# Power tables grown on VectorE alone with a shared low half, and more places for the table loads of the convolution

**Trace summary.** One profiled execution on the slowest core, in us unless ns is written; L12 is line 12 of the kernel. 1 busy time (PEld: TensorE's weight loads), 2 busy tenths in 40 slices (PEclk: granted clock), 3 DMA queues, 4 the chain that ended last, 5 costly groups with the idle time before them and its releaser, 6 DMA issues. The chain is left out here.

```text
span 1831.0 us, 30949 instructions; the slowest of 8 cores (1813.2 to 1831.0 us)
## 1 busy us (share of the span) xinstructions
PE 1543.2 (84%) x11205; PEld 1189.5 (65%) x11205; DVE 1249.6 (68%) x3073; ACT 695.8 (38%) x1348; POOL 570.4 (31%) x838
## 2 busy tenths in 40 slices
PE   4998676377989898489999999999999996378797
PEld 3776555255666555367787777777777775266675
DVE  4787776848645440476666676667766766899995
ACT  5997665142323211433333333333333322122222
POOL 3545765100000000044443443444343443022313
PEclk9999887788999999789999999999999998698999
DMA  3223453546888899712355555545555540899991
GB/s 99 70 76 104 108 135 81 144 115 161 218 209 214 215 228 242 235 55 67 93 156 151 157 156 155 154 142 155 150 159 153 145 157 1 288 310 319 321 328 46
DMA packets 182680, 296.22 MB, mean 162 GB/s; under 512 B 18280, under 2 KB 95848, under 8 KB 180480
## 3 DMA queue, kind: packets, MB, share of 16 engines
q1 hardware_dynamic: 132464, 255.11, 49.1%
q10 hardware_dynamic: 48640, 33.75, 6.8%
q0 software_dynamic: 1424, 5.37, 1.2%
HBM read 258.14 MB, written 103.15 MB: 197 GB/s over the span
## 5 line engine op out<-in xcount | busy, mean ns | idle before, releaser
L1533 POOL TENSOR_TENSOR rstdc<-varc,minus_half 128x1 f32<-128x1 f32 x192 | 153.5, 799 | 774.1 <-DVE varc L1351 774.1
L69 PE MATMUL zp<-g_hi,gw_hi 128*128 128x512 f32 x512 | 205.8, 402 | 22.3 <-DVE gw_lo L1450 22.3
L69 PE MATMUL zp<-g_hi,gw_lo 128*128 128x512 f32 x512 | 201.4, 393 | 0.0
L69 PE MATMUL zp<-g_lo,gw_hi 128*128 128x512 f32 x512 | 200.5, 392 | 0.0
L1802 DVE SCALAR_TENSOR_TENSOR mixed<-expert,gate,mixed 128x1024 f32<-128x1024 f32 x112 | 167.1, 1492 | 9.3 <-DMA expert<-tw_d 1.7
L830 PE MATMUL yp<-taps,u 128*64 128x128 f32 x1024 | 141.4, 407 | 13.4 <-DMA taps<-kernel_d 12.8
L1293 ACT ACTIVATE hp<-hp,gate_bias 128x512 f32<-128x512 f32 x64 | 42.4, 662 | 252.0 <-PE hp L69 252.0
L963 DVE TENSOR_TENSOR scan_a<-scan_same,states 128x64 f32<-128x64 f32 x248 | 55.8, 225 | 110.5 <-ACT states L886 102.1
L69 PEld LDWEIGHTS zp<-g_hi,gw_hi 128*128 128x128 f32 x512 | 97.1, 190 | 41.4 <-DVE gw_lo L1450 22.5
L1269 ACT ACTIVATE work<-zp,half_bias 128x512 f32<-128x512 f32 x64 | 44.0, 688 | 195.2 <-PE zp L69 195.2
L1417 DVE SCALAR_TENSOR_TENSOR work<-work 128x512 f32<-128x512 f32 x64 | 44.2, 690 | 106.3 <-ACT work L1271 106.3
(11 more groups left out here) (272 smaller groups left out, 3944.6 us busy)
## 6 DMA issues: line engine op xcount, KB each, us to landing
expert<-tw_d SPq DMA_DIRECT2D x128, 512.0 KB, 8.3
tw_d<-in_TW1T SPq DMA_DIRECT2D x64, 512.0 KB, 11.1
tw_d<-in_TW2T SPq DMA_DIRECT2D x64, 512.0 KB, 12.2
pg_in<-powers_d SPq DMA_DIRECT2D x64, 256.0 KB, 4.7
taps<-kernel_d SPq DMA_DIRECT2D x32, 512.0 KB, 7.3
pg_out<-powers_d SPq DMA_DIRECT2D x128, 128.0 KB, 6.3
y_d<-y_s ACTq DMA_DIRECT2D x32, 512.0 KB, 9.1
y_t<-y_d SPq DMA_DIRECT2D x64, 256.0 KB, 11.9
```

The source lines that it names most:

```text
L69: done = nc.tensor.matmul(out_, a, b, start=(first and k == 0 and m == 0), stop=(last and k == pairs - 1 and m == 2))
L1533: nc.gpsimd.tensor_tensor(rstdc[:, which, i], varc[:, which, i], s.minus_half[:, :], ALU.pow).then_inc(root[which], 1)
```

**Starting point.**

- time of the profiled execution: 1832.81 us
- span of its slowest core: 1831.0 us
- busy over the span: PE, DVE, ACT, POOL: 84%, 68%, 38%, 31%
- VectorE's first power round starts: 147.28 us
- end of the last early round: 328.3 us
- barrier passed, convolution starts: 336.0 us
- first turn of a table pair on TensorE: 339.0 us
- first step of batch 0's scan (phase 0 done): 390.4 us
- last input product of phase 1: 438.7 us
- first output product (phase 2): 439.7 us

**Computes.**

```python
x_in = x @ in_W.T + in_b                     # x is the normalised input, 8192 x 512
dt = jnp.exp(log_dt)
A = (-jnp.exp(log_A_real) + 1j * A_imag).astype(jnp.complex64)   # 512 channels x 32 states
dtA = A * dt[:, None].astype(jnp.complex64)
K = jnp.exp(dtA[:, :, None] * jnp.arange(Lseq, dtype=jnp.float32))
Ceff = Cc * (jnp.exp(dtA) - 1.0) / A
k = 2.0 * jnp.einsum('hn,hnl->hl', Ceff, K).real
y = causal convolution of x_in with k        # through an FFT in the reference
```

**Patch.** The early rounds are now 12 and the late ones 4, all on VectorE; GpSimd grows no table. Two rounds share one low table of 16 groups: levels 0 to 4 are done once for both, at double width, in low_table (in the convolution in the memory of states), and each round copies its half of it and does levels 5 and 6. The early rounds are cut in 36 pieces, where there were 33. In the convolution, the pairs of phase 0 have six places (three of their own, three in the memory of batch 1's states), those of phase 1 eleven (three of their own, eight in the Toeplitz memory), and from phase 2 on three as before. The first load into the Toeplitz memory waits until the late rounds are saved, and its clearing for the Toeplitz tiles, and with it their first load, waits for the taps of phase 1. The rest of the diff, left out here, renames a slice, moves a small buffer and puts the zeros in another part of the same memory.

```diff
 GB = 8
-ROUNDS = G * 7 // 8 // GB
-LATE_ROUNDS = 3
+ROUNDS = G // GB
+LATE_ROUNDS = 4
+LOW = 5
 TOP = POW - 2
-PW_STEPS = 2 + 4 * TOP + 4
-
-
-def grow_round(nc, dve, t, step, base, slot, b, third):
-
-    pw, pw_tmp, top_tmp, w_pow, root_b = t
-    groups = ds(b * GB, GB)
-    if third == 0:
+LOW_STEPS, HIGH_STEPS = 2 + 4 * LOW, 1 + 4 * (TOP + 1 - LOW)
+PAIR_STEPS = LOW_STEPS + 2 * HIGH_STEPS
+PIECES = 6
...
+def steps_after(r):
+
+    return r // 2 * PAIR_STEPS + LOW_STEPS + (r % 2 + 1) * HIGH_STEPS
+
+
+def double(nc, dve, t, step, done, groups, k, low, high, beside):
+
+    w_pow, count = t[3], 2 ** k
+    size = low.shape[1]
+    wr, wi = (w_pow[:, m, k, groups].unsqueeze(2).unsqueeze(2).to_broadcast([P, size, 2, count]) for m in range(2))
+    dve.wait_ge(step, done)
+    nc.vector.tensor_tensor(beside, low, wi, ALU.mult).then_inc(step, 1)
+    nc.vector.tensor_tensor(high, low, wr, ALU.mult).then_inc(step, 1)
+    dve.wait_ge(step, done + 2)
+    nc.vector.tensor_tensor(high[:, :, 0], high[:, :, 0], beside[:, :, 1], ALU.subtract).then_inc(step, 1)
+    nc.vector.tensor_tensor(high[:, :, 1], high[:, :, 1], beside[:, :, 0], ALU.add).then_inc(step, 1)
+
+
+def grow_low(nc, dve, t, step, base, pair, levels):
+
+    pw_tmp, root_b, table = t[1], t[4], t[5]
+    groups = ds(pair * 2 * GB, 2 * GB)
+    wide = pw_tmp[:, :, :, :].rearrange("p g m j -> p (g m j)").rearrange("p (g m j) -> p g m j", g=2 * GB, m=2)
+    if levels[0] == 0:
+        dve.wait_ge(step, base)
         for m in range(2):
-            nc.vector.tensor_copy(pw[:, slot, :, m, 0:1], root_b[:, m, groups].unsqueeze(2)).then_inc(step, 1)
-    for k in (range(4), range(4, TOP), (TOP,))[third]:
+            nc.vector.tensor_copy(table[:, :, m, 0:1], root_b[:, m, groups].unsqueeze(2)).then_inc(step, 1)
+    for k in levels:
         n = 2 ** k
-        wr, wi = (w_pow[:, m, k, groups].unsqueeze(2).unsqueeze(2).to_broadcast([P, GB, 2, n]) for m in range(2))
-        low, high = pw[:, slot, :, :, 0:n], pw[:, slot, :, :, n:2 * n]
-        beside = pw_tmp[:, :, :, 0:n] if k < TOP else top_tmp
-
-        dve.wait_ge(step, base + 2 + 4 * k)
-        nc.vector.tensor_tensor(beside, low, wi, ALU.mult).then_inc(step, 1)
-        nc.vector.tensor_tensor(high, low, wr, ALU.mult).then_inc(step, 1)
-        dve.wait_ge(step, base + 4 + 4 * k)
-        nc.vector.tensor_tensor(high[:, :, 0], high[:, :, 0], beside[:, :, 1], ALU.subtract).then_inc(step, 1)
-        nc.vector.tensor_tensor(high[:, :, 1], high[:, :, 1], beside[:, :, 0], ALU.add).then_inc(step, 1)
+        double(nc, dve, t, step, base + 2 + 4 * k, groups, k, table[:, :, :, 0:n], table[:, :, :, n:2 * n],
+               wide[:, :, :, 0:n])
+
+
+def grow_high(nc, dve, t, step, base, slot, r, top):
+
+    pw, pw_tmp, top_tmp, table = t[0], t[1], t[2], t[5]
+    groups, n = ds(r * GB, GB), 2 ** LOW
+    done = base + LOW_STEPS + r % 2 * HIGH_STEPS
+    if not top:
+        dve.wait_ge(step, done)
+        nc.vector.tensor_copy(pw[:, slot, :, :, 0:n], table[:, r % 2 * GB:(r % 2 + 1) * GB]).then_inc(step, 1)
+    for k in (range(LOW, TOP), (TOP,))[top]:
+        n = 2 ** k
+        double(nc, dve, t, step, done + 1 + 4 * (k - LOW), groups, k, pw[:, slot, :, :, 0:n], pw[:, slot, :, :, n:2 * n],
+               pw_tmp[:, :, :, 0:n] if k < TOP else top_tmp)
...
-        GQ = 4
-        pq = sb("pq", [P, GQ, 2, P])
-        pq_tmp = s.pq_tmp
+        low_table = sb("low_table", [P, 2 * GB, 2, 2 ** LOW])
...
-        def powers(dve, b, third):
-
-            if third == 0 and b >= 2:
-                dve.wait_ge(pw_saved[b % 2], 16 * (b // 2))
-            grow_round(nc, dve, (pw, pw_tmp, top_tmp[:, :, :, :], w_pow, root_b), pw_step, b * PW_STEPS, b % 2, b, third)
-
-        def pool_powers(pool, b, part):
-
-            groups = ds(b * GQ + POOL_FIRST, GQ)
-
-            count = [2 + 6 * n for n in (0, 3, 5)] + [2 + 6 * 6 + 3]
-            count = [0 if part == 0 else count[part]]
-
-            def link(ins):
-
-                count[0] += 1
-                ins.then_inc(pq_step, 1)
-                pool.wait_ge(pq_step, b * (2 + 6 * (POW - 1)) + count[0])
-                hold(pool, pool_passed)
-
-            if part == 0:
-
-                if b >= 1:
-                    pool.wait_ge(pq_saved, 16 * b)
-                    hold(pool, pool_passed)
-                for m in range(2):
...
-            for k, parts in (((0, "ri"), (1, "ri"), (2, "ri")), ((3, "ri"), (4, "ri")), ((5, "ri"), (6, "r")),
-                             ((6, "i"),))[part]:
-                n = 2 ** k
-                wr, wi = (w_pow[:, m, k, groups].unsqueeze(2).to_broadcast([P, GQ, n]) for m in range(2))
-                re, im, t = pq[:, :, 0, 0:n], pq[:, :, 1, 0:n], pq_tmp[:, :, 0:n]
-                for which in parts:
-                    high = pq[:, :, "ri".index(which), n:2 * n]
-                    a, c, sign = (wr, wi, ALU.subtract) if which == "r" else (wi, wr, ALU.add)
-                    link(nc.gpsimd.tensor_tensor(high, re, a, ALU.mult))
-                    link(nc.gpsimd.tensor_tensor(t, im, c, ALU.mult))
-                    link(nc.gpsimd.tensor_tensor(high, high, t, sign))
-            if part == 3:
-                save_powers(pool, s, groups, pq[:, :, :, :], pq_saved)
+        growing = (pw, pw_tmp, top_tmp[:, :, :, :], w_pow, root_b, low_table[:, :, :, :])
+
+        def powers(dve, n):
+
+            pair, piece = divmod(n, PIECES)
+            base = pair * PAIR_STEPS
+            if piece < 2:
+                grow_low(nc, dve, growing, pw_step, base, pair, (range(3), range(3, LOW))[piece])
+            else:
+                r, top = pair * 2 + (piece - 2) // 2, piece % 2
+                if r >= 2 and not top:
+                    dve.wait_ge(pw_saved[r % 2], 16 * (r // 2))
+                grow_high(nc, dve, growing, pw_step, base, r % 2, r, top)
...
-                    for n in range(grown, due(THIRDS, c, CH - done[0])):
-                        powers(dve, n // 3, n % 3)
+                    for n in range(grown, due(EARLY_ROUNDS // 2 * PIECES, c, CH - done[0])):
+                        powers(dve, n)
...
-                for c in range(-4, done[0]):
+                for c in range(-4, CH):
                     step(c)
-                pool.wait_ge(setup_ready, 1)
-                grown = 0
-                for c in range(done[0], CH):
-                    step(c)
-                    for n in range(grown, due(PARTS, c, CH - done[0] - 5)):
-                        pool_powers(pool, n // 4, n % 4)
-                        grown = n + 1
-                pool.wait_ge(pq_saved, 16 * POOL_ROUNDS)
...
-        XR, IR, PAIR, YR = 2, 6, 2, 2
+        XR, PAIR, YR = 2, 2, 2
+        STAY, BY_STATES, BY_TAPS = 3, 3, 8
...
+        by_states = (states[:, 1, 1 + 2 * GB:1 + 2 * GB + 8 * BY_STATES].rearrange("p c m g -> p (c m g)")
+                     .rearrange("p (n j m t) -> p n j m t", n=BY_STATES, j=PAIR, m=2))
+        by_taps = (taps[:, :, :, :].rearrange("p r j c -> p (r j c)")
+                   .rearrange("p (n j m t) -> p n j m t", n=BY_TAPS, j=PAIR, m=2))
+        homes = ([staying[:, i] for i in range(STAY)] + [by_states[:, i] for i in range(BY_STATES)]
+                 + [by_taps[:, i] for i in range(BY_TAPS)])
+        allowed = {0: range(STAY + BY_STATES), 1: [*range(STAY), *range(STAY + BY_STATES, len(homes))]}
+        home_of, before_in, turn_in, last_in, turns = [], [], [], {}, {}
+        for n in range(NBATCH * PAIRS):
+            at = min(allowed.get(n // PAIRS, range(STAY)), key=lambda i: (last_in.get(i, PAIRS - 0.5 if i >= STAY + BY_STATES else -1), i))
+            home_of.append(at)
+            before_in.append(last_in.get(at))
+            turns[at] = turns.get(at, 0) + 1
+            turn_in.append(turns[at])
+            last_in[at] = n
+        pg_in_loaded = [sem(f"pg_in_loaded{i}") for i in range(len(homes))]
+
+        def table_of(g):
+
+            return homes[home_of[g // PAIR]][:, g % PAIR]
...
-        LATE_STEPS, LATE_FIRST = LATE_ROUNDS * PW_STEPS, (ROUNDS - LATE_ROUNDS) * GB
+        LATE_STEPS, LATE_FIRST = LATE_ROUNDS // 2 * PAIR_STEPS, (ROUNDS - LATE_ROUNDS) * GB
+        late_low = (states[:, 1, 1:1 + 2 * GB].rearrange("p c m g -> p (c m g)")
+                    .rearrange("p (g m j) -> p g m j", g=2 * GB, m=2))
...
-                    if n >= IR // PAIR:
-                        sp.wait_ge(taps_made, (n * PAIR - IR) // QUADS + 1)
-                    if n == LATE_FIRST // PAIR:
+                    if before_in[n] is not None:
+                        sp.wait_ge(taps_made, before_in[n] * PAIR // QUADS + 1)
+                    if n == LATE_FIRST // PAIR or home_of[n] == STAY + BY_STATES:
                         for i in range(2):
                             sp.wait_ge(late_saved[i], 16 * ((LATE_ROUNDS + 1 - i) // 2))
-                    i = n % (IR // PAIR)
-                    sp.dma_start(pg_in[:, i * PAIR:(i + 1) * PAIR],
```

(90 more changed lines are left out.)

**Effect.** Run time went down by 3.5%.

The kernel after the change takes 1767.24 us (median of four runs, 1758.14 to 1878.25), the kernel before, run beside it, 1858.07 us (four runs, 1830.04 to 1931.57). The ratio, which leaves out the runs in which a part of the chip ran at a lower clock, is 0.9648, with a 95% interval of 0.9607 to 0.9689. The profiled execution took 1768.74 us, the span of its slowest core is 1766.9 us, 64 us less than before.

What follows compares the result with a forecast made beforehand. The prediction took TensorE (up to 100 us) and GpSimd's delay of the statistics (200 to 250 us) to bound the projection. From 1831 us it took 36 for the projection and 10 for the convolution: 1785, predicted as 1786, range 1768 to 1818.

Steps and rivals of the forecast that it cites:

- GpSimd delays the statistics, and with them the projection: Projection, 200 to 250 us: GpSimd's power operations delay the statistics, for which ScalarE waits 37.9 us; the change removes them.
- 36 us saved in the projection: Projection: powers end near 290 us, some stalls included, instead of 328, about 36 us saved.
- VectorE, not TensorE, sets the end of the projection: Projection from 147 us: VectorE's rounds and subtractions take 132 us, above TensorE's 112 us, so VectorE bounds it.
- VectorE's work hardly grows: Early rounds: one more on VectorE, but with shared low levels a pair takes 18.9 us instead of 21.0.
- Phase 0 (the first input phase of the convolution) at 42 us, by the late rounds or by transfers: Convolution start: six places cut 54 us to 42, bound by four late rounds (38 us) or 7 MB of transfers; 12 saved.
- 2 us for the clearing and reload of the Toeplitz memory: End of phase 1: clearing and reload now follow that phase and may show a little, 2 us off the gain.
- The sum: Whole kernel: 1831 - 36 - 10 = 1785 us, with the phases behind as before.
- The strongest way to no gain: Projection stays near 6 us a chunk; fourth late round and reload eat phase 0's gain: 1832 us; no chance of its own.

**Why the prediction was right, and where it was not.**

The main cause is GpSimd. It had to grow 16 groups' tables between the layer-norm statistics of the chunks, and the projection had to wait for the statistics. With the growing of these tables left out of the kernel before, and nothing else changed, VectorE's 11 early rounds took 127.8 us instead of 181.0, and the kernel 0.9736 of its time; the whole change reached 0.9648. The rest is phase 0, 11 us shorter by more places for the table loads.

- **GpSimd delays the statistics, and with them the projection: right.** ScalarE waited 37.9 us for the statistics before, and GpSimd waits for ScalarE after. Long pieces are not the harm: with the same work in 60 small pieces instead of 16 the ratio was 1.0066, and ScalarE's waits summed to 41.7 us. That GpSimd's load is the harm agrees with its busy time (101.9 of 150 us, and 31 us more of waits for its own last result), but part of the loss with small pieces is a longer wait for its saves (13.4 us instead of 4.7).
- **36 us saved in the projection: too small, 53 us were saved.** The term was mis-sized in two places. The start at 147 us and 132 us of work on VectorE, rounds and subtractions, give 279 us for the end of the powers, and about 11 us were added for stalls, to 290 (even so, 328 - 290 is 38 us, and 36 were taken); VectorE then waited 1.3 us for its subtractions in the whole stretch. And the prediction took 18.9 us for a pair of rounds, from the rows of a late round; an early pair took 18.1 us, which is 5 us less over six pairs. The measured end is 275.7 us.
- **VectorE, not TensorE, sets the end of the projection: right.** VectorE is busy 123.5 of 127.7 us there, TensorE 115.9 us.
- **VectorE's work hardly grows: right.** Without GpSimd's tables, twelve rounds with shared low levels took 127.5 us, twelve without sharing 138.5, and eleven without sharing 127.8. Sharing pays for the round that came over from GpSimd, and no more.
- **VectorE itself became faster: not in the prediction.** GpSimd's tables had also lengthened VectorE's operations: its busy time for the same eleven rounds and 31 subtractions was 136.1 us with them and 123.2 us without. This is 13 of the 53 us.
- **Phase 0 (the first input phase of the convolution) at 42 us, by the late rounds or by transfers: the size right, 43.3 us; which of the two, left open, differs from core to core.** The 42 us were taken 4 us above the 38 us of the late rounds, without a working, so that the size fits is partly luck. On the slowest core a late load ended the phase: VectorE was done with its four late rounds 37.8 us after the barrier and waited 5.5 us, and TensorE waited 4.4 us for that load ahead of the last product. On three of the eight cores the late rounds ended it, after 37.8 to 37.9 us. The places are what shortened it: with three places again it took 55.5 us and the ratio was 0.9722, against 0.9648.
- **2 us for the clearing and reload of the Toeplitz memory: wrong, 0.** The loads of phase 2 began only once that memory was cleared, and TensorE waited 9.3 us for the first table pair among them at the end of phase 1. But the last input product was at 365.8 us, and the first output product, at 375.2 us, waited 8.3 us for the scan of batch 0, so nothing of it showed.
- **The sum.** Forecast were 46 us, measured on the slowest core 64: 53 in the projection, 11 in phase 0, and near nothing behind. The median of 1767.24 us lies a little below the lower end of the range, 1768 us, and the profiled execution with 1768.74 us just within. Most of the distance from the 1786 us forecast is the undersized first term, 17 us.
- **The strongest way to no gain did not come.** It had VectorE's double pieces leave gaps in TensorE at a clock of 0.83. The granted clock of the stretch went from 0.85 to 0.98, TensorE's higher level nearly throughout. Before, TensorE waited for up to 10.1 us at a time there, for ScalarE's xn; in the kernel after its longest wait is 2.8 us.

**What to carry to other kernels.**

An engine that is busy for only a third of the kernel can still be the limit of one stage: read its busy time in that stage, and add its waits for its own last result, before it is given side work; if what it does beside that feeds the other engines, they wait with it. When work moves from one engine to another, size what the second does in the stretch from rows taken in the absence of the first, and don't add a reserve for stalls that the move itself takes away. A wait for a load of the next phase that stands in program order ahead of the last product of this one can make this phase as late as that load: here it did on five of eight cores.

**What the runs showed of the hardware.**

VectorE and GpSimd hold each other up when both read their two inputs from SBUF. The kernel before, both engines in time:

```profile
205.94 0.69 DVE L296 TENSOR_TENSOR xn_lo<-tp,xn_hi 128x512 fp32r<-128x512 f32 x1 [4.02 <-ACT xn_hi L536]
...
206.28 0.24 POOL L235 TENSOR_TENSOR pq_tmp<-pq,w_pow 128x32 f32<-128x32 f32 x1 [0.18 <-POOL pq L234]
...
206.55 1.22 DVE L95 TENSOR_TENSOR top_tmp<-pw,w_pow 128x1024 f32<-128x1024 f32 x1
...
206.70 1.17 POOL L236 TENSOR_TENSOR pq<-pq,pq_tmp 128x32 f32<-128x32 f32 x1 [0.18 <-POOL pq_tmp L235]
...
207.68 1.28 DVE L96 TENSOR_TENSOR pw<-pw,w_pow 128x1024 f32<-128x1024 f32 x1
...
208.05 1.06 POOL L234 TENSOR_TENSOR pq<-pq,w_pow 128x64 f32<-128x64 f32 x1 [0.18 <-POOL pq L236]
```

GpSimd's operation of 32 elements takes 0.24 us beside VectorE's subtraction, one of whose inputs (tp) lies in PSUM, and 1.17 us when it starts under VectorE's product of 1024 elements with both inputs in SBUF; it ends with that one (207.87 and 207.77 us). The starts say the same: the next operation of GpSimd follows 0.42 us behind the first and 1.35 us behind the second. The other way, VectorE's L96 of 512 elements, with both inputs in SBUF, took 864 ns on the mean beside GpSimd's tables and 684 ns without them. VectorE's L98, of the same size, whose second input top_tmp lies in PSUM, took 687 and 688 ns: it was not held up. The Trainium skill, "SBUF — State Buffer", section "Who interferes with whom", says that a VectorE instruction with two SBUF inputs contends with a GpSimd instruction that reads SBUF, and that one with at most one SBUF input, outside VectorE's 2-port perf modes, does not; by these three pairs of numbers the traces agree.

GpSimd's chained operations on small tiles cost 0.18 us each between one's end and the next one's start, beside 0.24 us for the operation itself, in the rows above. From 150 to 310 us of the kernel before the gaps add up to 27.2 us beside 65.7 us of power operations.
